# Two fused model layers on one core: a part of layer 1 moved into layer 0's program, routing in one instruction a round, new orders

**Profiler page.** The page is one execution under the profiler, slowest core; times in us unless marked ns, Lnnn a source line. Parts: engine busy times, 40 slices in busy tenths (PEclk is TensorE's granted clock), DMA queues, the critical chain, the costliest instruction groups (busy, mean ns, idle before and its releaser), DMA issues.

```text
span 1877.9 us, 44510 instructions
## 1 busy us (share of the span) xinstructions
PE 1684.6 (90%) x13607; PEld 1020.4 (54%) x13607; DVE 1466.5 (78%) x2770; ACT 1374.6 (73%) x3276; POOL 1399.3 (75%) x1151
## 2 busy tenths in 40 slices
PE   5889898998884879799999989989999999998897
PEld 3566566675662455246446446546455545544554
DVE  4745765747645359899898989989989989988896
ACT  3667766867751656877887887887887887896774
POOL 2434834726716058999899899899899899898996
PEclk9899999999997969899999999999999999999899
DMA  9344464364545652445436326426426446344430
GB/s 296 101 134 114 117 194 99 117 190 99 159 141 123 193 141 64 142 133 132 126 114 167 119 86 174 126 73 169 146 81 163 119 123 160 103 135 132 128 79 23
DMA packets 162137, 245.78 MB, mean 131 GB/s; under 512 B 32712, under 2 KB 107112, under 8 KB 161904
## 3 DMA queue, kind: packets, MB, share of 16 engines
q1 hardware_dynamic: 149616, 226.15, 42.3%
q0 software_dynamic: 12288, 16.79, 4.3%
HBM read 169.39 MB, written 73.47 MB: 129 GB/s over the span
## 4 chain that ended last, share of the span: by engine, by line
PE 33%; POOL 15%; issue 8%; DMA 3%; DVE 3%; SPq 2%; ACT 2%; POOLq 0%; DVEq 0%; ACTq 0%
PE bank L2268 30%; POOL HB L2213 9%; POOL HB L2219 5%; PE bank L2371 2%; SPq L2144 1%; POOL SD L2239 1%; DVE bank L2767 1%; DMA BC<-ssm_scratch 1%; PE bank L2277 1%; DVE HB L2767 1%; DMA dd_scratch<-U 1%; PE bank L2399 1%; DMA X<-x_scratch 1%; POOL U L2246 1%; DMA us_scratch<-SD 0%
## 5 line engine op out<-in xcount | busy, mean ns | idle before, releaser
L2213 POOL TENSOR_TENSOR HB<-DD,BC 128x512 f32<-128x512 f32 x512 | 643.2, 1283 | 79.8 <-PE bank L2268 60.9
L2559 ACT ACTIVATE bank<-DD,A 128x512 f32<-128x512 f32 x512 | 351.9, 691 | 116.6 <-DVE HB L2772 64.2
L2219 POOL TENSOR_TENSOR HB<-HB,BC 128x512 f32<-128x512 f32 x256 | 324.9, 1283 | 18.6 <-DVE HB L2767 18.5
L2767 DVE TENSOR_TENSOR_SCAN bank<-bank,HB 128x512 f32<-128x512 f32 x256 | 311.5, 1217 | 32.8 <-ACT bank L2559 18.3
L2767 DVE TENSOR_TENSOR_SCAN HB<-bank,HB 128x512 f32<-128x512 f32 x256 | 310.3, 1212 | 20.7 <-POOL HB L2213 17.5
L695 POOL DMA_INDIRECT X<-expert_out_scratch,slot x64 | 112.9, 1764 | 138.0 <-DMA expert_out_scratch<-YS 113.2
L2772 DVE TENSOR_TENSOR HB<-bank,BC 128x512 f32<-128x512 f32 x256 | 175.7, 686 | 14.8
L2268 PE MATMUL bank<-HB,fold 128*32 128x512 f32 x1024 | 140.6, 621 | 35.6 <-POOL HB L2219 18.5
L2371 PEld LDWEIGHTS bank<-ident,PR 128*128 128x128 f32 x768 | 89.0, 144 | 74.0 <-issue 43.8
L2268 PE MATMUL bank<-Ka,Qa 64*128 64x128 f32 (+1 forms) x768 | 112.6, 413 | 14.6 <-ACT PT L2493 14.4
L2371 PE MATMUL bank<-ident,PR 128*128 128x128 f32 x768 | 115.6, 282 | 11.1 <-ACT PR L2597 10.5
(11 more groups left out here) (284 smaller groups left out, 3735.3 us busy)
## 6 DMA issues: line engine op xcount, KB each, us to landing
DD<-dd_scratch SPq DMA_DIRECT2D x512, 128.0 KB, 3.6
ROW<-row_scratch SPq DMA_DIRECT2D x64, 256.0 KB
BC<-ssm_scratch SPq DMA_DIRECT2D x128, 128.0 KB, 5.3
US<-us_scratch SPq DMA_DIRECT2D x32, 512.0 KB, 5.1
XL<-sorted_scratch SPq DMA_DIRECT2D x92, 128.0 KB, 2.5
expert_out_scratch<-YS SPq DMA_DIRECT2D x92, 128.0 KB, 1.9
us_scratch<-U SPq DMA_DIRECT2D x8, 1024.0 KB, 4.2
us_scratch<-SD SPq DMA_DIRECT2D x8, 1024.0 KB, 6.7
```

Source lines behind the costliest of these rows:

```text
L2213: done(pool.tensor_tensor(HB[:, c % HR], du, bc, ALU.mult), "dbu")
L2219: done(pool.tensor_tensor(h, h, bc, ALU.mult), "cg")
L2559: done(act.activation(PD[n % 2][:], delta, ACT.Exp, scale=A[:, k:k + 1]), "dA")
L2767: done(dve.tensor_tensor_scan(h if n % 2 else dA, dA, h, 0.0, ALU.mult, ALU.add), "scan")
```

**Starting point.**

| what | before |
|---|---|
| median of three runs | 1880.22 us (1875.98 to 1889.43) |
| the profiled execution: time, span | 1879.71 us, 1877.9 us |
| PE busy | 1684.6 us (90%) |
| VectorE (DVE) busy | 1466.5 us (78%) |
| ScalarE (ACT) busy | 1374.6 us (73%) |
| GpSimd (POOL) busy | 1399.3 us (75%) |
| mean granted clock of TensorE | 0.962 |

**Task.**

```python
x = x + L0_attn(ln(x)) + L0_ffn(ln(x));  xn = ln(x);  x = x + L1_attn(xn) + L1_ffn(xn)

def L1_attn(x):                          # D_INNER 512, D_STATE 16, conv of 4 taps
    x_d, z = split(x @ W_in.T);  x_d = silu(conv(x_d) + conv_b)
    dt_raw, B_mat, C_mat = split(x_d @ W_x.T)
    delta = softplus(dt_raw * W_dt + b_dt)
    h = exp(delta * A) * h + delta * B_mat * x_d        # scan over 512 steps
    y = (sum(h * C_mat) + D_param * x_d) * silu(z);  return y @ W_out.T

def coor_descent(s, k):                  # routing scores of a sequence, 50 rounds
    for _ in range(50):
        a = log(k) - logsumexp(s + b);  b = -relu(s + a)
    return exp(s + a + b)
```

**Modification.** Layer 1's head of sequence 0 becomes steps of layer 0's program (`hl` to `hus`), at the end of its orders. The tiles it fills are now shared by both layers: layer 0's last sequence gives them up. Its products `del` and `du` are VectorE's there, in place of POOL's. The routing's scores lie as 8 partitions of 512, and a round is one VectorE instruction that takes the minimum, scales and sums. All order tables are made anew, layer 1's now as whole numbers for each sequence; they are left out here.

```diff
-                def layer1_first_loads():
-                    ...
-                    sp.dma_start(const["first_rows"][:], scr["xn2"][0].rearrange("(t p) d -> p t d", p=P)) ...
-                    sp.dma_start(const["first_weights"][:], w["L1_attn_W_in"].rearrange("(k p) n -> p k n", p=P)) ...
+                def head_load(i):
+                    if i == 0:
+                        for t in range(NT):
+                            sp.wait_ge(over[f"xn2_st{t}"], 16)
+                        after(sp, "xn1", B - 1, *range(NT))
+                        sp.dma_start(FX[:], scr["xn2"][0].rearrange("(t p) d -> p t d", p=P)) ...
+                    else:
+                        after(sp, "xt", B - 1, *range(ND))
+                        after(sp, "sx", B // GB - 1, *range(2 * TT))
+                        sp.dma_start(Win[:], w["L1_attn_W_in"].rearrange("(k p) n -> p k n", p=P)) ...
+                def head_rows(k):
+                    after(act, "hxt", 0, k)
+                    after(act, "kt", B - 1, *range(NT))
+                    after(act, "ou", B - 1, *range(NT))
+                    done(act.activation(HXT[:, k], banks.of["hxt", 0, k][:], ACT.Copy), "hxv" if k else "hxa")
+                def head_conv(k):
+                    after(act, "hin", 0, k)
+                    act.wait_ge(over["head_in"], 80)
+                    after(act, "sc", B - 1, *range(NT))
+                    done(act.activation(HU[:, k], banks.of["hin", 0, k][:], ACT.Identity, bias=cb[:, k:k + 1],
+                                        scale=cw[:, k, CONV - 1:CONV]), "hci")
+                def head_magnitude(k):
+                    act.wait_ge(over["hdt_in"], 16)
+                    after(act, "qt", B - 1, *range(NT))
+                    after(act, "qs", B - 1, *range(NT))
+                    done(act.activation(HSD[:, k], HSSM[:], ACT.Abs, bias=bdt[:, k:k + 1], scale=Wdt[:, k:k + 1]), "hab")
+                def head_deltas(g):
+                    after(dve, "hsl", 0, g)
+                    after(dve, "hre", 0, 2 * g, 2 * g + 1)
+                    done(dve.tensor_tensor(HSD[:, pair(g)], HRL[g][:], HSD[:, pair(g)], ALU.add), "hde")
+                def head_times_u(g):
+                    ...
+                    done(dve.tensor_tensor(HU[:, pair(g)], HSD[:, pair(g)], HU[:, pair(g)], ALU.mult), "hdu")
+                def head_store(g):
+                    after(sp, "hdu", 0, g)
+                    for c, src in enumerate((HSD, HU)):
+                        sp.dma_start(scr["dd"][0, 2 * P * g:2 * P * (g + 1), c].rearrange("(k p) t -> p k t", p=P),
+                                     src[:, pair(g)]).then_inc(const[f"first_dma{g}"], 16)
...
-                def shares(i):
-                    ...
-                    done(pe.matmul(bank[:, i % 2 * B:(i % 2 + 1) * B], kinv[:], part[:], start=True, stop=True), "rp")
-                def smaller(i):
-                    r = limit(i)
-                    ...
-                    done(dve.tensor_tensor(mins[:], es[:], bc(r, NT), ALU.min), "rm")
-                def sum_smaller(i):
-                    ...
-                    done(dve.tensor_reduce(part[:], mins[:], X_AXIS, ALU.add), "rr")
+                def sum_smaller(i):
+                    r = limit(i)
+                    done(dve.scalar_tensor_tensor(out=rows[0:B], in0=es[0:B], scalar=r,
+                                                  in1=kinv[0:B].broadcast_to([B, T]), op0=ALU.min, op1=ALU.mult,
+                                                  accum_out=part[0:B, i % 2:i % 2 + 1]), "rt")
...
                 def dd_ld(b, i):
-                    sp.wait_ge(over["del_dma"], 16 * (b + 1))
-                    sp.wait_ge(over["du_dma"], 16 * (b + 1))
+                    if b:
+                        sp.wait_ge(over["del_dma"], 16 * b)
+                        sp.wait_ge(over["du_dma"], 16 * b)
+                    else:
+                        sp.wait_ge(const[f"first_dma{i // 8}"], 32)
...
+            "SD": queries[:, 0:NB * T].rearrange("p (k t) -> p k t", k=NB), "G": values[:].rearrange("p (k t) -> p k t", k=NB),
+            "U": turned[:].rearrange("p (k t) -> p k t", k=NB), "XT1": keys[:].rearrange("p (k t) -> p k t", k=ND),
+            "Sel": scaled[:].rearrange("p (t q) -> p t q", t=NT), "SSM": keys_turned[:, 0:T], "KR": keys_turned[:, T:2 * T],
```

More of the change, by code:

```diff
@@ L284, in plan_of @@
-def plan_of(period, table, first={}, last={}):
-    at = {}
-    for b in range(B):
-        rows = {**table, **(first if b == 0 else last if b == B - 1 else {})}
-        at.update({(kind, b, i): period * b + x for kind, row in rows.items() for i, x in enumerate(row)
-                   if x is not None})
+    "x_ld": [0, 19, 54, 269, 421, 869, 1128, 1686],
+    "bn": [12, 11, 10, 9, 31, 35, 28, 25, 86, 84, 83, 72, 304, 307, 303, 299, 460, 466, 455, 451, 900, 902, 899,
+        897, 1196, 1203, 1189, 1184, 1732, 1784, 1762, 1750],
@@ new lines @@
+    "agg": [13, 39, 88, 311, 471, 903, 1211, 1788],
[4 rows of a table added]
+    "xta": [23, 119, 281, 441, 938, 1438, 1715, 2182],
+    "xtv": [22, 114, 301, 423, 942, 1328, 1702, 2095],
+    "sm": [24, 122, 309, 669, 947, 1443, 1724, 2185],
+    "smc": [27, 148, 319, 675, 959, 1451, 1749, 2198],
[10 rows of a table added]
+    "src": [44, 183, 339, 820, 1395, 1599, 1837, 2358],
+    "rst": [45, 187, 342, 825, 1399, 1605, 1841, 2365],
+    "er": [60, 244, 376, 932, 1227, 1725, 1842, 2452],
+    "rld": [51, 56, 73, 82, 206, 199, 285, 243, 392, 442, 727, 749, 834, 879, 958, 1007, 1410, 1449, 1493, 1520,
[9 rows of a table added]
@@ new lines @@
+    "sca": [330, 216, 254, 263, 229, 293, 277, 280, 365, 300, 314, 373, 388, 381, 387, 340, 979, 812, 854, 872, 833,
[53 rows of a table added]
+    "yst": [487, 482, 497, 499, 515, 529, 558, 531, 542, 581, 591, 585, 599, 620, 630, 645, 632, 666, 670, 673, 688,
[4 rows of a table added]
+    "gad": [708, 723, 739, 730, 766, 1045, 1062, 716, 745, 754, 883, 777, 929, 1097, 1110, 1036, 1457, 1467, 1490,
[4 rows of a table added]
+    "hxt": [2929, 2923],
+    "hxa": [2935],
+    "hxv": [2927],
+    "hin": [2961, 2965, 2946, 2973],
+    "hci": [2967, 2970, 2950, 2979],
+    "hcv": [2971, 2974, 2977, 2975, 2980, 2987, 2951, 2954, 2956, 2983, 2990, 2995],
@@ new lines, with plan_of @@
+    "hsi": [2982, 2991, 2957, 3000],
+    "hz": [2952, 2958, 2949, 2940],
+    "hzc": [2960, 2963, 2955, 2947],
+    "hss": [3006],
+    "hsc": [3027],
+    "hst": [3030],
+    "hdt": [3045],
+    "hgs": [2964],
+    "hus": [3004, 2968],
+    "hab": [3091, 3062, 3069, 3067],
+    "hse": [3095, 3077],
+    "hsl": [3097, 3085],
+    "hre": [3072, 3081, 3088, 3094],
+    "hde": [3099, 3096],
+    "hdu": [3101, 3098],
+    "hds": [3102, 3100],
+}
+def plan_of(table):
+    at = {(kind, b, i): x for kind, rows in table.items() for b, row in enumerate(rows) for i, x in enumerate(row)
+          if x is not None}
@@ L336, in layer0_freed @@
         return [("xt", b, int(kind == "xtv"))]
+    if kind in ("hxa", "hxv"):
+        return [("hxt", b, int(kind == "hxv"))]
+    if kind == "hcv":
+        return [("hin", b, i // 3)] if i % 3 == 2 else []
     if kind == "at":
@@ L351, in ordered_plan @@
     for kind, row in table.items():
-        n = len(row) // (B // GB if kind in GROUPED else B)
+        n = len(row) // (1 if kind in HEAD else B // GB if kind in GROUPED else B)
         at.update({(kind, *divmod(j, n)): x for j, x in enumerate(row)})
@@ L377, in layer0 @@
         XI, XN1 = const["rows_in"], const["rows_normed"]
+        Wx, cw, cb, Wdt, bdt = (const[n] for n in ("Wx", "cw", "cb", "Wdt", "bdt"))
+        FX, Win, HXT, HU = const["first_rows"], const["first_weights"], const["XT1"], const["U"]
+        HG, HSD, HSSM = const["G"], const["SD"], const["SSM"]
+        HRL = [HXT, const["Sel"].rearrange("p (a t) q -> p a (t q)", a=2)]
         X, XN, XT = sb("X", [2, NT, D]), sb("XN", [NT, D]), sb("XT", [2, ND, T])
@@ L516, in weights @@
                          w["L1_ffn_q_routing_token"].rearrange("(o d) -> o d", o=1).broadcast_to([P, D])),
+                        ("head_in", Wx[:], w["L1_attn_W_x"].rearrange(rows, p=P)),
+                        ("head_in", cw[:], w["L1_attn_conv_w"].rearrange("(k p) o n -> p k (o n)", p=P)),
+                        ("head_in", cb[:], w["L1_attn_conv_b"]),
+                        ("head_in", Wdt[:], w["L1_attn_W_dt"]),
+                        ("head_in", bdt[:], w["L1_attn_b_dt"]),
                     ]
@@ new lines, in head_u_store, with head_ssm_store @@
+                def head_u_store(i):
+                    if i:
+                        after(sp, "hgs", 0, 0)
+                    else:
+                        after(sp, "hsi", 0, *range(NB))
+                    src, sent = (HG, "hg_dma") if i else (HU, "hu_dma")
+                    sp.dma_start(scr["us"][0, :, i].rearrange("(k p) t -> p k t", p=P), src[:]).then_inc(over[sent], 16)
+                def head_ssm_store():
+                    after(sp, "hsc", 0, 0)
```

(234 more changed lines are left out.)

494 lines of the change are left out of this document (155 added, 339 removed), and 671 rows, old and new, of tables (AT, FIRST, L0_ORDER, L1_ORDER).

**Estimate beforehand.** Layer 1 was taken as bound by TensorE (PE) where it runs full. Layer 0's end at 622 plus 1222 us for layer 1 made 1844, about 1846 us for the timed median, with 1820 to 1875 in 8 cases of 10.

**Effect.** Slower: a run takes 2.0% more time than it did.

The changed kernel took 1918.24 us (median of ten runs, 1913.57 to 1924.54) against 1881.24 for the kernel before (ten runs, 1875.98 to 1890.72). The ratio is 1.0199, with a 95% interval of 1.0176 to 1.0222: 2% slower. The profiled execution has a span of 1913.8 us against 1877.9, that is 35.9 us more.

What follows compares the result with a forecast made beforehand.

Steps and rivals of the forecast that it cites:

- The head moves into a hole: End of layer 0, where PE is busy 20.8 of 48.5 us: taking the head lets layer 0 end at 622, not 608.
- The head's own chain: Layer 1's first head, from projection to products, now at layer 0's end: estimated at some 35 to 40 us long.
- The first scan starts 50 us earlier: Start of layer 1: first scan start near 630 us instead of 679.5, though not all 50 us are gained.
- The sum over PE: Layer 1 on PE: its 1195 us lose 34 and become 1161 us of work, taking 1222 us at 95% busy.
- Little from the routing: Routing rounds in layer 1: one VectorE instruction each, some 19 us more VectorE in 50 rounds, chain no longer.
- The strongest way to the other side: New orders block 4 us in each of eight batches, head stretches layer 0 by 30 us: about 1895; no own chance.

**Why the prediction was wrong.**

The kernel became 2% slower, mainly because layer 0's new order by itself costs it 29.7 us: put alone into the kernel before, it moved layer 1's start from 608.2 to 637.9 us and made the kernel 1.0139 times as long, 1910.27 us against 1884.92. The rest of the difference of 35.9 us adds up from traces as +9.3 us that the head's steps bring to layer 0, and -3.1 us by which layer 1's program is shorter. Those 3.1 can be parted too: with its old order this program took 9.0 us less than before, and the new order took 5.9 of them. Layer 1's program took 1269.7 and 1269.2 us in the two traces with the old one, and 1266.5 to 1267.4 in four with the new one behind the new layer 0. Behind layer 0 in its old order it took 1271.3 with its new order and 1260.7 with its old: 10.6 us, so the 9.0 and the 5.9, which rest on one trace, are good to some 5 us. Layer 0 has a scatter of its own: with the same layer 0 in four kernels, layer 1 started between 642.5 and 650.6 us.

The parts depend on what they are added to. On top of the new order the head costs 9.3 us; put into layer 0's old order, in the place tried, it moved layer 1's start from 608.2 to 641.1 and 646.2 us in two kernels, and these took 1911.55 and 1921.81 us. So the old order with the head in it was no faster than the new one.

Point by point:

- **The head moves into a hole, and layer 0 ends at 622 us.** This step failed. Layer 0 ended at 647.2. The prediction took layer 0's orders as they were and added 14 us for the head. The term that was missing is the 29.7 us of the new order. The diff said that all orders were made anew, and the prediction gave that only a sentence on the other side, with 4 us in each sequence of the periodic part. The periodic part came out the same (1039.7 and 1039.8 us), and the loss lay in layer 0: the scatter to the experts was 12.9 us late in the first group of sequences, on time in the second, 19.4 late in the third. Which of its steps cause it was not isolated; the trace shows a PE that is less busy (425.4 of the first 500 us with the new order alone, 439.9 before), not one wait that stands for it.
- **The head's own chain takes 35 to 40 us.** This failed too, though the new order hides it. From its first turn of rows on PE to its last product the chain took 49.1 us in the kernel after (595.0 to 644.0) and 57.1 with layer 0's old order (585.9 to 643.0), on queues that it shares with the last steps of sequence 7. In both it is what ends layer 0: sequence 7's last store was issued 7.9 and 12.8 us ahead of the head's last. So it owes to luck that the head added only 9.3 us, less than the 14 allowed: the new order had made what stands beside it late as well.
- **The first scan starts 50 us earlier, near 630 us instead of 680.** The first POOL product of the scan started 10.6 us later (690.1 against 679.5), and the first scan 8.7 later (694.3 against 685.6). Counted from the program's start the product came 42.9 us in, where the prediction had let 8 pass. Layer 1's start holds more than the head: 10.4 MB of weights and scan inputs, which kept the DMA engines 89% busy over these 47 us, the scaling of the weights, attention's projections and the first scores, which had all run beside the head. With the first loads put ahead of the heavy weights the first product came 28.9 us earlier in the program, and the program still took 1266.5 us, against 1266.6 without that move.
- **The sum over PE: 1161 us of work at 95% busy take 1222 us.** The prediction read 1137 us of PE work behind 680 us, 95% of the time. The trace of the kernel before has 1117.4, which is 93.3% (the first two numbers are length and PE's busy time):

```profile
680.00:1877.90 1197.90, 1117.41 (x6358) 629.54 (x6358) 1072.10 (x1461) 945.44 (x2045) 1090.86 (x867) 0.98 0.44 120
```

The slip hardly moves the forecast: 1176.0 us of work in all of layer 1, less 34, at 93.3% make 1224 us. PE's busy time did fall by 33.6 us, from 1176.0 to 1142.4, but that the prediction had said 34 is in part luck, as it counted 9.6 us of the routing's matmuls, those up to 668 us, and all of them take 21.3. The time fell by 3.1. What failed is that the busy share of the periodic part was carried into stretches in which PE isn't what bounds: in the kernel after PE is busy 24.2 of the first 47.1 us and 140.3 of the next 179.7. PE work that leaves such a stretch leaves idle time behind.
- **Little from the routing.** This held as far as VectorE's time goes. VectorE had about 22 us more to do in layer 1 (1118.4 against 1096.1; the prediction had said 19). With 47 of the rounds cut to 8 columns, which took some 24 us of them away, the program still took 1266.8 us.
- **The strongest way to the other side** was new orders that block 4 us in each of eight sequences of the periodic part and a head that stretches layer 0 by 30 us, 1895 us in all. It named the new orders, but in the wrong place, and the measured time lies beyond it: new tables that touch every queue of both layers are a change of their own, which the rows of the kernel before can't price.

Why sequence 0 takes 179.7 us in the new order is only partly told. With the old order of layer 1 it took 155.3 us, though some of its work then stood in a start that was 10.1 us longer; start and scans together took 212.5 us instead of 226.8. One piece that stands in the new order alone is a single VectorE instruction that took 9.8 us, the subject of the last section; what it costs in the end was not measured. No run parts the rest, and no run tried a head placed well in layer 0's old order: with the head's steps ahead of sequence 7's last ones, layer 0's last stage grew from 51.4 to 81.7 us. So whether the moved head alone can pay stays open. What is measured of it, 9.3 us more in layer 0 (33 to 38 in the old order) and 9.0 less in layer 1, says that it paid nothing in the places tried.

**What to carry to other kernels.**

Take a regenerated order as a separate change with a price of its own: put it alone into the old kernel first. Work moved off a start-up chain returns its length only if nothing else has been hiding beside it, so list what else must happen there (loads, scalings, first products) before you subtract. Where a chain moves onto queues that others use, its length grows by their steps: follow it to its last store, and compare that with the end of what it was to hide beside. And a busy share may be carried over only to stretches that the same engine bounds.

**What the runs showed of the hardware.**

A short VectorE instruction stood for nearly 10 us, and ended only when POOL's row of instructions did. In the kernel after, line 2939, a `scalar_tensor_tensor` of 128x128 that reads two SBUF tiles, has a median of 0.52 us. The one at 839.05 took 9.83. The timeline of VectorE and POOL around it (start, length, engine, line):

```profile
838.01 2.47 POOL L2428 TENSOR_TENSOR HB<-DD,BC 128x512 f32<-128x512 f32 x2
...
839.05 9.83 DVE L2939 SCALAR_TENSOR_TENSOR scaled<-keys_turned,KC,before 128x128 f32<-128x128 f32 x1
...
840.46 1.25 POOL L2434 TENSOR_TENSOR HB<-HB,BC 128x512 f32<-128x512 f32 x1
...
841.67 2.33 POOL L2454 TENSOR_TENSOR queries<-keys,queries 128x1024 f32<-128x1024 f32 x1
...
843.97 1.25 POOL L2428 TENSOR_TENSOR HB<-DD,BC 128x512 f32<-128x512 f32 x1
...
845.19 2.33 POOL L2461 TENSOR_TENSOR turned<-queries,turned 128x1024 f32<-128x1024 f32 x1
...
847.48 1.25 POOL L2428 TENSOR_TENSOR HB<-DD,BC 128x512 f32<-128x512 f32 x1
...
848.82 0.68 DVE L2957 TENSOR_TENSOR HB<-bank,BC 128x512 f32<-128x512 f32 x1
...
849.56 1.94 PE L2483 MATMUL bank<-HB,fold 128*32 128x512 f32 x8 [7.17 <-DVE HB L2957]
```

POOL ran without a gap from 838.01 to 848.7, and the instruction ended 0.15 us behind it, at 848.88. PE then had waited 7.2 us for the VectorE product behind it. In the kernel before the same step's maximum is 5.35 us, at 1702.7, and it ended 0.14 us behind a row of POOL instructions too. In the traces of the four other kernels with the new order of layer 1 the same instruction took 8.4 to 9.8 us, and in the three with the old order (the kernel before among them) nothing like it stands in sequence 0, so it goes with the order. No run took POOL's work away there: that POOL is the cause is read from these ends. The Trainium skill states, in "SBUF — State Buffer", under "Who interferes with whom", that VectorE and GpSimd share one pair of SBUF ports under an exclusive lock. This trace agrees, in that the instruction ended with POOL's row, and adds that the wait can span six instructions of POOL, not one. The profile has these 9.83 us as one busy VectorE instruction, so they show in no list of waits.
